# The bound of the indirect transfers' row numbers held in a register for a whole series

**Trace summary.** One profiled execution on the slowest core, in us unless ns is written; L12 is line 12 of the kernel. 1 busy time (PEld: TensorE's weight loads), 2 busy tenths in 40 slices (PEclk: granted clock), 3 DMA queues, 4 the chain that ended last, 5 costly groups with the idle time before them and its releaser, 6 DMA issues. The chain is left out here.

```text
span 1355.4 us, 36775 instructions
## 1 busy us (share of the span) xinstructions
PE 1165.2 (86%) x9261; PEld 1049.6 (77%) x9286; DVE 998.3 (74%) x3063; ACT 1074.6 (79%) x4216; POOL 828.4 (61%) x847
## 2 busy tenths in 40 slices
PE   1599999999999999999999949999888788899900
PEld 1499999999999999999999947888755555588700
DVE  3599999999999999877777835878555555599800
ACT  0267777777777878999999977988899999998810
POOL 2467777787777765555555547767257770017775
PEclk9999999999999999999999988999999999999955
DMA  2434444444444433444444338888799998897510
GB/s 75 154 110 146 133 143 147 146 140 143 138 136 147 150 120 122 131 140 139 139 139 137 109 118 250 284 262 276 245 292 299 296 295 260 245 287 245 167 46 30
DMA packets 139093, 236.62 MB, mean 175 GB/s; under 512 B 20011, under 2 KB 34926, under 8 KB 138889
## 3 DMA queue, kind: packets, MB, share of 16 engines
q1 hardware_dynamic: 126216, 210.89, 47.4%
q0 software_dynamic: 12800, 24.85, 7.0%
HBM read 140.44 MB, written 96.54 MB: 175 GB/s over the span
## 5 line engine op out<-in xcount | busy, mean ns | idle before, releaser
L899 POOL TENSOR_TENSOR x<-v,ln_raw 128x512 f32<-128x512 f32 x123 | 128.9, 1048 | 177.4 <-DVE inv L799 172.4
L1094 ACT ACTIVATE junk<-bank 128x128 f32<-128x128 f32 x592 | 194.1, 540 | 0.0
L1106 ACT ACTIVATE x<-bank,nmean,inv 128x128 f32<-128x128 f32 x392 | 187.6, 875 | 0.0
L758 DVE BATCH_NORM_STATS2 ln_raw<-results 128x6 f32<-128x256 f32 x492 | 182.6, 418 | 4.4 <-ACT results L712 4.3
L1060 PE MATMUL bank<-wbuf,x1T 128*128 128x128 f32 x1184 | 183.1, 277 | 0.0
L1060 PEld LDWEIGHTS bank<-wbuf,x1T 128*128 128x128 f32 x1184 | 170.9, 195 | 7.7 <-issue 0.3
L1215 POOL DMA_INDIRECT out_dram<-results,out_idx x100 | 99.9, 999 | 123.2 <-DMA out_dram<-x 93.0
L1094 ACT ACTIVATION_READ_ACCUMULATOR junk<-bank 128x1 f32 x592 | 173.8, 470 | 0.0
L907 POOL TENSOR_TENSOR xb<-xg,bias 128x512 f32<-128x512 f32 x123 | 159.3, 1296 | 6.5 <-PE bank L623 6.5
L1087 ACT COPY x1T<-bank 128x512 f32<-128x512 f32 x148 | 123.4, 834 | 31.4 <-PE bank L1025 30.7
L598 PE MATMUL bank<-wbuf,results 128*128 128x128 f32 x984 | 144.3, 278 | 0.0
(11 more groups left out here) (181 smaller groups left out, 3291.2 us busy)
## 6 DMA issues: line engine op xcount, KB each, us to landing
x_table<-x SPq DMA_DIRECT2D x122, 256.0 KB, 2.0
h_table<-results SPq DMA_DIRECT2D x122, 256.0 KB
rows<-h_table SPq DMA_DIRECT2D x122, 256.0 KB
xg<-x_table SPq DMA_DIRECT2D x122, 256.0 KB, 3.7
xg<-in_x_dram SPq DMA_DIRECT2D x97, 256.0 KB, 2.7
out_dram<-x SPq DMA_DIRECT2D x97, 256.0 KB
inv_count<-inv_line SPq DMA_DIRECT2D x27, 256.0 KB, 4.2
rows<-x_table SPq DMA_DIRECT2D x25, 256.0 KB
```

Of the source, the lines that this page charges most:

```text
L758: ins = V.bn_stats(ln_raw[:, at.i % 2, layer, pair, :], row_pair(of, pair))
L899: Q.tensor_tensor(x1[:, n % 3], v3[:, n % 2], on_rows(ln_part(1 - at.i % 2, 1)[:, 2]), ALU.subtract).then_inc(x1_centred, 1)
L1094: nc.scalar.activation(junk[:, j, :], bank[2 + n % 6][:, j * F:(j + 1) * F], ACT.Square, accum_out=ssq[:, n % 2, j:j + 1]).then_inc(ssq_re ...
L1106: ins = nc.scalar.activation(to[:, j, :], bank[2 + n % 6][:, j * F:(j + 1) * F], ACT.Identity, bias=nmean[:, at.i % 2, j:j + 1], scale=inv ...
```

**Starting point.**

- time, median of 3 runs: 1354.06 us (1353.63 to 1359.51)
- the profiled execution: 1357.17 us
- its span in the profile: 1355.4 us
- TensorE, busy share of the span: 86%
- VectorE, ScalarE, GpSimd: 74%, 79%, 61%
- transfers at the edges' destinations (L877): 100, 102.7 us busy
- messages of the first convolution (L1180): 100, 100.1 us busy
- messages of the second convolution (L1203): 100, 99.6 us busy
- scatter (L1215): 100, 99.9 us busy

**Task.**

```python
agg = jax.ops.segment_sum(edge_attr, edge_dst, num_segments=x.shape[0])
h = jnp.concatenate([x, agg, u_exp], axis=1)
h = _layer_norm(jax.nn.relu(h @ W1 + b1), g1, be1)
h = _layer_norm(jax.nn.relu(h @ W2 + b2), g2, be2)
return h @ W3 + b3
...
msg = x[src]
agg = jax.ops.segment_sum(msg, dst, num_segments=num_nodes)
mean = agg / jnp.maximum(cnt, 1.0)[:, None]
out = mean @ W_l.T + b_l + x @ W_r.T
norm = jnp.linalg.norm(out, axis=-1, keepdims=True)
return out / jnp.maximum(norm, EPS)
...
x = _layernorm(x + _L0_gnn_ref(...), axis=-1)
x = _layernorm(x + _L1_gnn_ref(...), axis=-1)
```

**Modification.**

```diff
             def _(pool):
                 Q = nc.gpsimd
+                last_row = pool.to_reg(N - 1)
...
-                                             bounds_check=N - 1, oob_is_err=False).then_inc(xd_in[e], 16)
+                                             bounds_check=last_row, oob_is_err=False).then_inc(xd_in[e], 16)
...
             def _(pool):
                 Q = nc.gpsimd
+                last_row = pool.to_reg(ROWS - 1)
...
-                                             bounds_check=ROWS - 1, oob_is_err=False).then_inc(msg1_in[e], 16)
+                                             bounds_check=last_row, oob_is_err=False).then_inc(msg1_in[e], 16)
...
-                                             bounds_check=ROWS - 1, oob_is_err=False).then_inc(msg2_in[g % RING], 16)
+                                             bounds_check=last_row, oob_is_err=False).then_inc(msg2_in[g % RING], 16)
...
+                last_row = pool.to_reg(N - 1)
                 for n in range(L2):
...
-                                                 bounds_check=N - 1, oob_is_err=False).then_inc(scattered, 16)
+                                                 bounds_check=last_row, oob_is_err=False).then_inc(scattered, 16)
```

**Outcome.** About level: a run takes 0.47% less time than it did.

The changed kernel took 1349.47 us (median of 6 runs, 1348.38 to 1351.31) against 1355.62 us before (6 runs, 1353.63 to 1359.51): a ratio of 0.9953, 95% interval 0.9936 to 0.9970. A second comparison, made later with the experiments (11 runs against 21 on one chip), gave 1349.38 against 1353.22 us, a ratio of 0.9975, interval 0.9966 to 0.9984.

The account below looks back on a forecast made before the run. It took GpSimd to bound the kernel where the change counts most; 25 early groups give back 0.75 us, perhaps twice that, the scatter nothing, so 1354.06 - 1, about 1353 us, in 1348.5 to 1356.5 us.

Parts of the forecast that it names:

- expected gain of 1 us: Whole kernel: the early gathers' 0.75 us, perhaps twice that, taken as 1 us off 1354.06 us.
- Most of the moves do not lie on the path: Scatter: sequencer runs ahead, last move done at 1327.9 us, last transfer starts at 1343.7 us; its 129 us stay.
- the gap of 0.30 us between transfers belongs to the engine: Scatter: behind 1328 us no move is left, yet the 0.30 us gap is unchanged, so it is not the move's.
- The early gathers are the one place where a move is exposed: Second phase's early gathers: a 0.03 us move before 0.51 us of issue, within 0.87 us behind each group's index copy.
- GpSimd sets the pace there: Early gathers: GpSimd sets the pace of 5.98 us for each edge group.
- 25 groups give back 25 x 0.03 = 0.75 us, perhaps twice that: Early gathers: one exposed move of 0.03 us per group saved, 0.75 us, perhaps twice that with the move's own dispatch.
- 11.6 us if every move lay on the path: All GpSimd work: 400 removed register moves of 29 ns, 11.6 us in all if every one lay on the path.
- The strongest way to the other side: Early gathers: 0.51 us issue is waiting for the register just written; 12.8 us fall away, about 1341 us; 7 in 100.

**Why the prediction was right, and where its reasoning was not.**

**The time and the direction.** It said 1353 us, no change that counts, in 1348.5 to 1356.5 us. The kernel took 1349.47 us, 0.47% under the kernel before in the first comparison and 0.25% (3.4 us) in the larger one. The small size was right; the expected gain of 1 us was not, by a factor of three to four in the larger comparison and of six in the first. That the result stayed inside is in part luck: 1349.47 us lies 1 us above the lower end of the range and 0.47% just short of the 0.5%, and the effect that the prediction missed reached only seven of the 25 groups; with the other 18, which stand in a loop, written out as well the kernel took 0.9945 of the time before (0.9928 to 0.9961).

**Main cause.** The time comes from the 25 groups of early gathers in the second phase, and there from where the wait for the copied row numbers stands. By the theory, which the runs bear out, it stood before on the register move, an instruction of GpSimd's sequencer: the move's row starts 0.03 us behind the copy's end, and a further 0.51 us of issue lie behind it. With the move gone the wait stands on the transfer, issued ahead: the idle time behind the copy fell from 0.79 to 0.27 us in the groups that are written out, seven of the 25 (in the first of them from 0.83 to 0.55). The 18 groups in a loop went only from 0.87 to 0.81 us, since there an increment of a semaphore still stands between the wait and the transfer. Together 3.4 + 1.2 = 4.6 us, of which some 4 us show in the length of the stretch (147.3 to 143.2 us) and 3.4 us in the time of the larger comparison. With one semaphore increment put in the move's place, and no register written, the time went back to 1.0003 of the kernel before; with all 400 moves kept and only each group's first one put ahead of the wait, in the two series that have such a wait, it fell to 0.9966.

**"Most of the moves do not lie on the path": right.** The prediction read from the scatter that the gap of 0.30 us between transfers belongs to the engine, since it stays behind the last move. The scatter took 129.1 us before and 129.0 after. With the register in the first phase, the late gathers and the scatter but not in the early gathers, the kernel took 1.0001 of the time before.

**"The early gathers are the one place where a move is exposed": right** for the end time, and so is that GpSimd sets the pace there in the kernel before: with the register in that series alone the kernel took 0.9976 of the time before, against 0.9975 with all four.

**"25 groups give back 25 x 0.03 = 0.75 us, perhaps twice that": the step that failed.** It priced a move at its own 29 ns. It read one group, from the loop, and held it for all 25; and it took the 0.51 us of issue behind the move for a part of every start. By the reading above they are the sequencer's work on the transfer, and where no move or increment stood between the copy and the transfer the idle time was shorter by as much (0.79 to 0.27 us). For the groups in the loop the price was about right, 0.066 us each, the "perhaps twice that" which it allowed; for the seven written out it was 0.5 us. The term was 4.6 us, in place of 0.75 to 1.5. The bound of "11.6 us if every move lay on the path" rested on the same price, and so bounded nothing.

**The strongest way to the other side** named those 0.51 us, 25 x 0.51 = 12.8 us, for a transfer that waits for the register just written, with 7 chances in 100. The 0.51 us were the right ones to suspect, the reason was not (with the increment that writes no register the transfer starts 0.82 us behind the copy, with the move 0.79 us), and it reached seven groups of 25. With the loop written out as well all groups but the first have 0.27 us and the stretch shrinks by another 9.2 us, but the time fell only to 0.9945 of the kernel before, because TensorE then sets the pace.

**What stays open.** The first comparison's ratio, 0.9953, lies below the later 0.9975; the intervals just touch (0.9936 to 0.9970, 0.9966 to 0.9984). In its two profiles 1.9 us of the difference stand in the first phase, whose end lay between 805.6 and 812.1 us over eight profiles, differing by chip and run without following the change, and 1.5 us between the last early and the first late transfer, a stretch that did not follow it either. What makes them differ was not looked into, nor was the gain in time split between the seven written-out groups and the loop.

**What to carry to other kernels.**

Here an instruction of the sequencer's own between a wait and an indirect transfer of GpSimd, a register move of 29 ns or a semaphore increment of 17 ns, cost the engine not its own time but 0.52 and 0.55 us (0.27 us of idle time without it, 0.79 and 0.82 with it, in the written-out groups), about the 0.51 us of issue that stood behind it. Where an engine idles behind such an instruction, look at what carries the wait, and try such instructions ahead of it. Price it only where that engine sets the pace, and look at each kind of place: here a loop and the written-out code around it behaved differently, and one sampled group stood for the wrong ones. A gap that stands between all transfers may stay as it is without the moves: 0.30 us in the scatter with and without them, where the last move was done 15.8 us ahead of the last transfer.

**What the runs showed of the hardware that was not expected.**

In the kernel before 0.51 us lie between the move of an early group's first indirect transfer and the move of its second (815.97 to 816.47 us in a written-out group; the earlier trace rows has the same 0.51 us in the loop). They are read as the sequencer's time for that one transfer. In the changed kernel, in a written-out group, no move or increment stands between the copy and the transfer that waits for it, and the transfer starts 0.27 us behind the copy (at 814.28 us). So by that reading at least 0.24 us of the 0.51 lay ahead of the copy's end, during the engine's earlier work. In the written-out groups but the first it starts 0.79 to 0.80 us behind the copy with a move there (kernel before) and 0.81 to 0.82 us with an increment (increment in the move's place), and in the loop 0.81 to 0.91 us (these two kernels and the changed one). At the very first group of the second phase only half as much was won, 0.28 us for 0.52 (0.83 to 0.55 us). There the transfer starts 0.73 us behind the start of the copy, about the 0.72 us that it starts behind the end of a move elsewhere, which fits an issue that begins only with the copy; it was not tested. Between the scatter's transfers that stand back to back 0.30 to 0.31 us are left, with moves (from 1334.6 to 1343.7 us in the kernel before) and without (1327.3 to 1336.3 us in the changed one).
